# Moving the next graph's first logits out of the dense slots in a two-layer graph-attention kernel

## What was changed

Logits of the next graph's head 0 go from slots 16 to 19 to slots 14 to 17; their two casts from slot 18 and from the start of the next turn's slot 0 to slots 16 and 18. GpSimd takes both low halves ahead of the bias and relu of `v`. The row sums and the row scale, on which these logits depend, come one slot earlier (but for the first). The side job `x1t` comes one slot later, `q`, `k` and `v` two.

```diff
-          16: ((H, 0),), 17: ((H, 1),), 18: ((H, 2),), 19: ((H, 3),)}
-ROUND_AHEAD = {0: (0, 1), 8: (2, 0), 12: (3, 0)}
-ROUND_BEHIND = {4: (1, 0), 5: (1, 1), 8: (2, 1), 12: (3, 1), 18: (H, 0)}
+          14: ((H, 0),), 15: ((H, 1),), 16: ((H, 2),), 17: ((H, 3),)}
+ROUND_AHEAD = {8: (2, 0), 12: (3, 0)}
+ROUND_BEHIND = {4: (1, 0), 5: (1, 1), 8: (2, 1), 12: (3, 1), 16: (H, 0), 18: (H, 1)}
 ROUND_FREE = {1: -1, 2: 7, 3: 11, H: 15}
-ROWSUMS = {5: 0, 7: 1, 12: 2, 13: 3}
-ROW_SCALE = 14
+ROWSUMS = {5: 0, 6: 1, 11: 2, 12: 3}
+ROW_SCALE = 13
...
-PREV_JOBS = {13: "x1t", 14: "q", 15: "k", 16: "v"}
+PREV_JOBS = {14: "x1t", 16: "q", 17: "k", 18: "v"}
...
                 if t.heads:
-                    split_lo(t.unit(0), 0, 1)
...
                     op.then_inc(s_adj_r, 1)
+                if t.next:
+                    split_lo(t.unit(H), 0, 0)
+                    split_lo(t.unit(H), 0, 1)
                 if t.prev:
...
-                if t.next:
-                    split_lo(t.unit(H), 0, 0)
```

## The computation

```python
# layer 0, per head h
f1 = support[h] @ u[h];  f2 = support[h] @ v[h]
logits = f1[None, :] + f2[:, None]
w      = where(logits >= 0, logits, 0.2 * logits)      # 512 x 512
masked = w @ where(row_is_zero, 1e-6, adj)             # 512 x 512 x 512
attn   = softmax(where(masked != 0, masked, -inf))     # 0 where masked
out_h  = attn @ support[h]
x1 = layernorm(x + tanh(concat(out_h) + bias + x @ proj_w.T + proj_b))
# layer 1
q, k, v = relu(x1 @ Wq.T + bq), relu(x1 @ Wk.T + bk), relu(x1 @ Wv.T + bv)
h   = clip((q @ k.T) * adj, 0, 9e13) - 9e15 * (1 - adj)
out = layernorm(x1 + softmax(h) @ v)
```

## Where the time went without the edit

| | |
|---|---|
| time, median of 3 runs | 988.22 us |
| profiled execution: time / span | 986.14 us / 984.2 us |
| TensorE matmul (PE) busy | 903.0 us (92%) |
| VectorE (DVE) busy | 754.6 us (77%) |
| ScalarE (ACT) busy | 713.3 us (72%) |
| GpSimd (POOL) busy | 505.8 us (51%) |
| granted TensorE clock, mean | 0.989 |

### One profiled run, no edit

How to read it: one execution, slowest core, us unless ns; L and a number is a source line. 1 busy time by engine, 2 the same in 40 slices (tenths; PEclk the granted TensorE clock), 3 DMA queues, 4 the chain that set the end, 5 groups by cost and what they waited for, 6 DMA issues and landing times. The chain is left out here.

```text
span 984.2 us, 15999 instructions
## 1 busy us (share of the span) xinstructions
PE 903.0 (92%) x5072; PEld 680.2 (69%) x5072; DVE 754.6 (77%) x1719; ACT 713.3 (72%) x1505; POOL 505.8 (51%) x342
## 2 busy tenths in 40 slices
PE   0798999999999999999999999999999999999965
PEld 0585867686776768677676877767687776768633
DVE  0566788797888879788887978878797887878744
ACT  2677777877877787787778778777877877786622
POOL 1646546456464645646464564646456464645311
PEclk9999999999999999999999999999999999999977
DMA  4512110222312022221202222120222112000000
GB/s 125 101 63 46 66 35 22 71 50 65 46 53 57 23 72 50 65 46 49 62 23 71 51 65 46 46 66 22 71 52 65 46 41 69 23 12 12 12 11 11
DMA packets 65554, 48.86 MB, mean 50 GB/s; under 512 B 2752, under 2 KB 55232, under 8 KB 65472
## 3 DMA queue, kind: packets, MB, share of 16 engines
q1 hardware_dynamic: 65472, 47.85, 18.8%
HBM read 42.60 MB, written 5.24 MB: 49 GB/s over the span
## 5 line engine op out<-in xcount | busy, mean ns | idle before, releaser
L765 POOL TENSOR_TENSOR w_lo<-w,w_hi 128x1024 fp32r<-128x1024 f32 x128 | 305.2, 2384 | 252.1 <-DVE w_hi L613 252.1
L367 PE MATMUL score<-adj_r,w_hi 128*128 128x512 f32 x1024 | 315.4, 429 | 3.9 <-POOL w_lo L765 3.9
L367 PE MATMUL score<-adj_r,w_lo 128*128 128x512 f32 x1024 | 281.4, 396 | 0.0
L505 ACT ACTIVATE prob<-neg_h,neg_max 128x512 f32<-128x512 f32 x256 | 183.5, 717 | 98.0 <-DVE neg_max L587 97.4
L577 DVE TENSOR_SCALAR zero_pen<-score 128x512 bf16<-128x512 f32 x256 | 175.2, 684 | 99.7 <-PE score L367 97.5
L516 ACT COPY probT<-flip 128x512 f32<-128x512 f32 x320 | 184.6, 577 | 73.3 <-PE flip L384 72.5
L367 PEld LDWEIGHTS score<-adj_r,w_lo 128*128 128x128 f32 x1024 | 192.7, 188 | 47.0
L367 PEld LDWEIGHTS score<-adj_r,w_hi 128*128 128x128 f32 x1024 | 179.2, 190 | 57.0 <-issue 26.8
L384 PEld LDWEIGHTS flip<-ident,prob 128*128 128x128 f32 x1280 | 158.3, 141 | 83.4 <-issue 25.8
L527 ACT ACTIVATE w<-f_all,f,row_scale 128x512 f32<-128x512 f32 x256 | 203.1, 813 | 11.1 <-DMA f_all<-f_rows_dram 11.1
L587 DVE CUSTOM_DVE_ANT_0 neg_h<-score,zero_pen 128x512 f32<-128x512 f32 x256 | 177.1, 692 | 34.9 <-DVE zero_pen L577 1.2
(11 more groups left out here) (64 smaller groups left out, 795.6 us busy)
## 6 DMA issues: line engine op xcount, KB each, us to landing
adj_sb<-in_adj SPq DMA_DIRECT2D x16, 1024.0 KB, 6.2
f_all<-f_rows_dram SPq DMA_DIRECT2D x64, 256.0 KB, 9.9
xT_sb<-in_xT SPq DMA_DIRECT2D x16, 256.0 KB, 3.0
x_sb<-in_x SPq DMA_DIRECT2D x16, 256.0 KB, 2.9
out<-out_sb SPq DMA_DIRECT2D x16, 256.0 KB, 2.5
f_rows_dram<-f_rows SPq DMA_DIRECT2D x16, 64.0 KB, 1.5
wp<-in_w SPq DMA_DIRECT2D x1, 64.0 KB, 1.8
uv_row<-in_v SPq DMA_DIRECT2D x1, 64.0 KB, 3.0
```

Of the source, the lines that this page charges most:

```text
L367: mm = nc.tensor.matmul(score[s % RING][:], part[:, b, i * P:(i + 1) * P], adj_r[t.p][:, b, :], start=(part is w_hi[k] and b == 0), stop=( ...
L505: op = nc.scalar.activation(prob[s % RING][:], neg_h[s % RING][:], ACT.Exp, scale=-1.0, bias=neg_max[t.p][:, i, h:h + 1], accum_out=sums[t ...
L765: nc.gpsimd.tensor_tensor(w_lo[h % 2][:, part, :], w[h % 2][:, part, :], w_hi[h % 2][:, part, :].bitcast(F32), ALU.subtract).then_inc(s_lo, 1)
```

## Timing with the edit

About level: a run takes 0.37% more time than it did.

The changed kernel took 991.14 us (median of 20 runs, 988.84 to 993.96) against 987.10 us of the kernel before (20 runs, 985.76 to 990.26), a ratio of 1.0037 (95% interval 1.0028 to 1.0045). The forecast was 968 us, with a range of 959 to 978 us.

The account below looks back on a forecast made before the run. The prediction took TensorE to bound the kernel, standing still in slot 14 and the dense slots only; 13 us from the dense slots plus 7 us from slots 13 to 16 made 20 us, so 968 us, range 959 to 978.

Parts of the forecast that it names:

- VectorE's stall for the row sums shrinks, which is off the path: VectorE's wait for the row sums gets shorter, without effect on the time; no size given.
- nothing is added in work: Whole kernel: the change adds no work to any engine, so no cost was counted for it.
- the dense slots: Dense slots: without cast and logits the mask, exponential and copies start about 1.2 us earlier; 0.9 us a turn, about 13 us.
- slots 13 to 16: Slots 13 to 16: q's 0.77 us wait goes, a new one of about 0.3 us comes in slot 16; about 7 us.
- The stated way to the slower side: Slots 14 and 15: two logits of 0.82 us delay ScalarE's exponentials and copies, no dense gain; near 1001 us, slower 0.04.

Follow-up runs that it names:

- the fastest version: The changed kernel with row sums in slots 5, 6, 7, 9, row scale in 10, x1t in 13, q, k, v in 15, 16, 17: 956.57 us, ratio 0.9667.

## Looking back

### Why the prediction was wrong

The main cause of the measured +0.4% is one small VectorE instruction. The multiply of f1 by the row scale, 128x16 elements, took 0.175 us before the change and 2.24 us after it, because the change moved it to where GpSimd has just started the 2.4 us subtraction that makes head 3's last low half. The next mask waits behind it on VectorE, ScalarE waits for that mask, and TensorE for ScalarE's copies: a turn took 57.7 us, and takes 55.6 us once the multiply is out of VectorE's way. With this multiply alone left out (f1 then stays unscaled in rows without neighbours) the changed kernel took 963.6 us, a ratio of 0.973 to the kernel before; with the multiply moved to GpSimd, all work done, 963.3 us; with the row sums and row scale moved to slots 5 to 10, where GpSimd has nothing long to do, 962.9 us. So the change without this collision gains 2.6% (ratio 0.9739), and the collision costs all of that and 0.4% more.

**Failed: "VectorE's stall for the row sums shrinks, which is off the path", and with it "nothing is added in work".** I read the 1.5 us that VectorE waited for the row sums as idle time that could only shrink at no cost. It shrank, and what it had done went with it: it had held the multiply until GpSimd was through (GpSimd's subtraction ended at 515.44 us, the multiply began at 516.27 us). I took the multiply's 0.17 us with it to its new place, without a look at what GpSimd does there. The trace of the kernel before had the sign: a VectorE instruction of the same 128x16 elements took 1.86 us behind a GpSimd instruction of 1.90 us that had started 0.06 us ahead of it, and 0.17 us without one. The row move by itself, made in the kernel before, cost 25 us (1014.9 against 989.9 us); made without the multiply it cost nothing (990.1 us, ratio 1.000). That the multiply is held by GpSimd, and not late for an operand, shows in its length: with GpSimd's 2.4 us instruction cut into four it took 0.60 us and the kernel 971.4 us.

The Trainium skill, page "SBUF — State Buffer", section "Who interferes with whom", says that a VectorE instruction with two SBUF inputs contends with a GpSimd instruction that reads SBUF, and that one with at most one SBUF input does not, outside the modes that use both ports. The Trainium skill says on the same page, section "Summary: rules for kernel authors", that the second one to issue blocks until the first is done. By that rule the multiply is held and the mask, with one input in PSUM, is not; the traces agree, with 2.24 us for the one and, with the row sums early, 0.69 us for the other under the same subtraction.

**Right in kind, under-sized: the dense slots.** I gave 0.9 us a turn, 13 us in all, of 1.1 us of waits for copies. The stretch from the first dense score to the head values went from 7.01 to 5.70 us, 1.31 us a turn. With the row sums early in both kernels, the moved logits and casts took the time from 981.6 to 963.4 us, 18 us. Nearly all of the wait for the copies went (18.1 us in all before, 2.5 us with the row sums early and the logits and casts moved), and the waits were more than their rows said: a matmul's end is modelled, and where nothing is waited for the transpose starts 0.16 us before that modelled end, so the row of the wait in front of it is too short by as much.

**Right once the collision is away: slots 13 to 16.** I expected that q, two slots behind x1T, would wait no more, that 0.45 us a turn would be kept, and that a new wait of 0.3 us for the low half would come. With the multiply on GpSimd and all else as in the change, the rest of the turn, from the head values to the next first dense score, fell from 50.51 to 49.85 us (0.66 us); q's wait for x1T was gone and the weight load of the first score of slot 16 waited 0.33 us for the low half, as expected (0.32 us with the early row sums). In the changed kernel as it was the rest rose to 52.06 us, as the late mask of slot 13 made the transpose in slot 16 wait 0.74 us and k 0.94 us for q. The later jobs were not the only way to this gain. Early row sums alone, with all else as before, took 7.5 us off (981.6 against 989.1 us) and the rest down to 49.88 us: the row sum in slot 12 had stood ahead of ScalarE's copy of x1T. Once the row sums are early, putting the jobs back changes nothing (963.4 against 962.9 us, the intervals of the ratios overlap).

**The stated way to the slower side was not what happened.** I had ScalarE overloaded by two logits in slots 14 and 15. ScalarE's queue did pass the delay on, but it was not its source: all the logits were in slots 14 to 17 in the kernels that took 963 us.

So the sum of 968 us was near for this change without the collision (963.3 us measured, with the multiply on GpSimd) and missed 2.2 us a turn, the difference between 52.06 and 49.85 us for the rest of the turn.

### What to carry to other kernels

A short wait that ends at a known event can be what keeps an instruction clear of another engine. Before a wait is removed or an instruction moved on VectorE, lay GpSimd's timeline over the new place: what is to be feared there is the length of GpSimd's instruction, not that of the moved one. What was held here were instructions with all inputs in SBUF; masks that read PSUM were not. Where the two must meet, put the small operation on GpSimd itself, or into one of its gaps; both gave the whole loss back here (963.3 and 962.9 us against 991.1).

When a bundle of moves comes out near zero, run each alone: here moving the row sums and the row scale cost 25 us by itself, and moving the logits and casts gained 18 us once the collision was out of the way.

### What the runs showed that was not expected

- One stalled instruction of 128x16 elements costs 1.8 us a turn when the mask behind it releases ScalarE, and ScalarE's fixed order holds the copy of q: the row move alone lengthened a turn from 57.52 to 59.31 us.
- Casts, with a single SBUF input, are held as well: the 128x1024 cast took 0.69 us in the median of its 128, 1.06 us in the dense slots of the kernel before, where a subtraction of GpSimd still ran for 0.51 us, and 2.80 us when one had started 0.11 us ahead of it. Masks that read the score from PSUM kept their 0.69 us under GpSimd's subtraction.
- Moves of this kind don't add. With the row sums early, the later jobs were worth nothing beside the moved logits and casts, and cost 35 us (981.6 to 1016.5 us) without them: they pushed GpSimd's low half onto the cast in the dense slots, 1.73 us a turn. TensorE stood still for 2.38 us there, and in four turns the granted clock was then 0.50 for some 3 us, and the head values took 5.34 us instead of 3.64 us.
- What sets the 956.6 us of the fastest version was not pursued.
